# One-hot comparison on a PSUM operand, early contexts in the second transpose bank, another order of loads and casts

## The edit

The copy of the logits to SBUF is gone: the eight largest and their indices are found in the logits in PSUM, and the indices are written to PSUM, beside the logits in bank `t1`. The comparison (`gates_onehot`) then reads its indices from PSUM and the constant from SBUF, and it stands in slot lag 12 (13 before). Bank `t1` is given back by the comparison, not by the copy. The contexts of groups 0 to 6 are accumulated in `t1` and not in `t0`. The small matmuls that spread the weights' largest values go to the third bank of `px`. Loads of x 2 and 3 stand ahead of the expert weights' loads; the expert bias rows are loaded from ScalarE's queue, and the steps that cast the expert weights stand one slot later. The orders of all phases are other ones, and the phase `fill` begins at slot 3 (4 before).

```diff
-EARLY_O, EARLY_K = 4, 10
+EARLY_O, EARLY_K, EARLY_C = 4, 10, 7
...
-    topi=12, gap=12, oh=13, e2=12, ...
+    topi=12, gap=12, oh=12, e2=12, ...
-PREPARE = dict(fold=3, largest=5, top=6, scale=7, raw=8, high=9, mix=9, low=10, use=11)
+PREPARE = dict(fold=4, cast=5, largest=6, top=7, scale=8, raw=9, high=10, mix=9, low=11, use=11)
...
-PHASES = [(0, 'boot'), (4, 'fill'), (9, 'ramp'), (13, 'main'), (33, 'drain'), (41, 'tail')]
+PHASES = [(0, 'boot'), (3, 'fill'), (9, 'ramp'), (13, 'main'), (33, 'drain'), (41, 'tail')]
...
-        logit, top, top_i = sb("logit", [P, 2, T, E]), sb("top", [P, 2, T, 8]), sb("top_i", [P, 2, T, 8], U32)
+        top = sb("top", [P, 2, T, 8])
...
-        ctx_ps = t0[:, 0:P + 1]
+        logit = t1[:, 0:T * E].rearrange("p (t e) -> p t e", t=T)
+        top_i = t1[:, T * E:2 * T * E].bitcast(U32).rearrange("p (t e) -> p t e", t=T)
...
+        def ctx_ps(m):
+            return (t1 if m < EARLY_C else t0)[:, 0:P + 1]
...
             load(0)
             load(1)
+            load(2)
+            load(3)
...
-            load(2)
-            sp.wait_ge(S["folded"], 2)
-            sp.dma_start(we[P - 1:P, :], expert_b...).then_inc(S["w_cast"], 16)
-            sp.dma_start(wr[P - 1:P, :], router_b...).then_inc(S["w_cast"], 16)
...
-                take("t0", (S["csum"], m + 1))
+                take("t1" if m < EARLY_C else "t0", (S["csum"], m + 1))
...
-                take("t1", (S["logit"], m + 1))
+                take("t1", (S["oh"], m + 1))
...
-            def gates_logit(m):
-                dve.wait_ge(S["rout"], m + 1)
-                at_least(dve, S["topi"], m - 1)
-                v.tensor_copy(logit[:, m % 2, :, :], t1[:, 0:T * E].rearrange("p (t e) -> p t e", t=T)).then_inc(S["logit"], 1)
...
-                    last = v.max(top[:, m % 2, t, :], logit[:, m % 2, t, :])
+                    last = v.max(top[:, m % 2, t, :], logit[:, t, :])
...
-                    last = v.max_index(top_i[:, r, t, :], top[:, r, t, :], logit[:, r, t, :])
+                    last = v.max_index(top_i[:, t, :], top[:, m % 2, t, :], logit[:, t, :])
...
             def gates_onehot(m):
                 dve.wait_ge(S["topi"], m + 1)
                 at_least(dve, S["gate"], m - 1)
                 v.tensor_tensor(oh12[:, m % 2, :, :, :], expert_no[:, :, :].rearrange("p (t k) e -> p t k e", t=T),
-                                top_i[:, m % 2, :, 0:2].unsqueeze(3).to_broadcast([P, T, 2, E]), ALU.is_equal).then_inc(S["oh"], 1)
+                                top_i[:, :, 0:2].unsqueeze(3).to_broadcast([P, T, 2, E]), ALU.is_equal).then_inc(S["oh"], 1)
```

More of the change, by code:

```diff
@@ L45 @@
     kmax=1, bound=1, kexp=2, shrink=2, ket=2, ke=2, ctx=2, csum=2, rk=2, cn=2, cturn=2, cnt=2, cv=2, cm=2, mixp=3, mix=3,
-    o=10, st3=10, x2=11, st2=11, xn2=12, x2t=12, hi2=12, lo2=12, rout=12, logit=12, top=12,
-    topi=12, gap=12, oh=13, e2=12, e2p=13, r2=13, gb=13, gc=13, gate=13, experts=14, weigh=14, prod=14, prod3=14,
+    o=10, st3=10, x2=11, st2=11, xn2=12, x2t=12, hi2=12, lo2=12, rout=12, top=12,
+    topi=12, gap=12, oh=12, e2=12, e2p=13, r2=13, gb=13, gc=13, gate=13, experts=14, weigh=14, prod=14, prod3=14,
     sum3=15, pairs=15, ysum=15, y=15, store=16, finish=14,
 )
-PREPARE = dict(fold=3, largest=5, top=6, scale=7, raw=8, high=9, mix=9, low=10, use=11)
+PREPARE = dict(fold=4, cast=5, largest=6, top=7, scale=8, raw=9, high=10, mix=9, low=11, use=11)
 ALL_ON_DVE = 20
@@ L57 @@
     "boot": dict(
[L58 to L64, removed]
+        pe=("mixp qt o x1t experts.0.0 ket kt experts.0.1 experts.1.0 q ctx experts.1.1 prepare experts.2.0 experts.2.1 "
+            "experts.3.0 experts.3.1 x2t cturn rout cv"),
@@ new lines @@
+        act=("cnt e2p hi2 kexp hi1 qtc e2 prod.0 rlog prod3 nmean prod.1 cn rexp prod.2 prepare ke shrink prod.3 qexp"),
+        pool=("ysum xn2 gate gc gb xn1 qn y prepare sum3 gap pairs"),
+        dve=("qsub x2.0 st1.0 x2.1 weigh.0.0 topi st3.0 weigh.0.1 weigh.0.2 mix st2.0 st1.1 lo1 oh weigh.0.3 weigh.1.0 "
+            "prepare weigh.1.1 kmax weigh.1.2 x2.2 qmax weigh.1.3 r2 top bound weigh.2.0 st2.1 weigh.2.1 qsum finish.0 "
+            "weigh.2.2 csum rk weigh.2.3 x2.3 st3.1 cm lo2 qr weigh.3.0 weigh.3.1 weigh.3.2 finish.1 weigh.3.3"),
@@ L65 @@
     ),
     "fill": dict(
[L67 to L73, removed]
+        pe=("experts.0.0 q experts.0.1 qt x1t experts.1.0 experts.1.1 o cv rout prepare experts.2.0 cturn experts.2.1 "
+            "experts.3.0 x2t ket mixp kt ctx experts.3.1"),
@@ new lines @@
+        act=("prod.0 cnt prepare kexp hi1 prod.1 e2p rlog nmean prod3 qexp rexp e2 qtc prod.2 hi2 ke shrink prod.3 cn"),
+        pool=("ysum pairs xn1 qn gc prepare gap xn2 y sum3 gb gate"),
+        dve=("qsum weigh.0.0 oh lo2 x2.0 st1.0 cm qmax st1.1 mix weigh.0.1 st3.0 weigh.0.2 topi top st2.0 qr weigh.0.3 "
+            "qsub x2.1 lo1 finish.0 prepare weigh.1.0 kmax finish.1 r2 bound weigh.1.1 weigh.1.2 weigh.1.3 weigh.2.0 "
+            "weigh.2.1 x2.2 weigh.2.2 weigh.2.3 weigh.3.0 weigh.3.1 st3.1 x2.3 rk weigh.3.2 weigh.3.3 csum st2.1"),
@@ L74 @@
     ),
     "ramp": dict(
[L76 to L82, removed]
+        pe=("qt experts.0.0 x1t q experts.0.1 mixp experts.1.0 experts.1.1 experts.2.0 experts.2.1 experts.3.0 x2t o "
+            "prepare rout ket experts.3.1 kt ctx cturn cv"),
@@ new lines @@
+        act=("qexp qtc hi1 shrink hi2 e2p kexp ke prod3 rlog nmean prod.0 rexp prod.1 prepare cn prod.2 cnt e2 prod.3"),
+        pool=("pairs gb qn gc sum3 xn1 y xn2 gap prepare gate ysum"),
+        dve=("x2.0 x2.1 x2.2 weigh.0.0 st1.0 weigh.0.1 x2.3 weigh.0.2 qsum weigh.0.3 weigh.1.0 st2.0 weigh.1.1 finish.0 "
+            "weigh.1.2 st2.1 weigh.1.3 lo1 qmax weigh.2.0 weigh.2.1 mix finish.1 st1.1 lo2 qr weigh.2.2 st3.0 top "
+            "weigh.2.3 st3.1 weigh.3.0 topi qsub weigh.3.1 weigh.3.2 kmax csum rk r2 prepare oh bound weigh.3.3 cm"),
@@ L83 @@
     ),
     "main": dict(
[L85 to L91, removed]
+        pe=("qt experts.0.0 x1t experts.0.1 experts.1.0 q x2t mixp experts.1.1 experts.2.0 ket o rout ctx experts.2.1 kt "
+            "experts.3.0 cturn experts.3.1 prepare cv"),
@@ new lines @@
+        act=("qtc hi1 kexp prod.0 e2p hi2 qexp prepare ke shrink prod.1 nmean rlog rexp cn prod.2 cnt e2 prod3 prod.3"),
+        pool=("qn prepare xn1 xn2 gb pairs gc ysum gate sum3 y gap"),
+        dve=("prepare x2.0 x2.1 x2.2 x2.3 st1.0 weigh.0.0 st1.1 weigh.0.1 st2.0 weigh.0.2 lo1 weigh.0.3 finish.0 weigh.1.0 "
+            "qmax mix weigh.1.1 r2 qsub weigh.1.2 lo2 weigh.1.3 weigh.2.0 st2.1 qsum st3.0 qr st3.1 top weigh.2.1 csum "
+            "weigh.2.2 rk topi weigh.2.3 weigh.3.0 kmax weigh.3.1 oh weigh.3.2 bound weigh.3.3 finish.1 cm"),
@@ L92 @@
     ),
     "drain": dict(
[L94 to L100, removed]
+        pe=("experts.0.0 prepare mixp x1t qt experts.0.1 experts.1.0 ket q x2t experts.1.1 ctx experts.2.0 o kt cturn "
+            "experts.2.1 rout experts.3.0 cv experts.3.1"),
@@ new lines @@
+        act=("kexp qtc e2p shrink ke prod.0 qexp prod.1 hi2 cn cnt hi1 rlog prod.2 nmean rexp prod3 prod.3 e2 prepare"),
+        pool=("qn xn2 pairs ysum gb xn1 gc sum3 y gap prepare gate"),
+        dve=("x2.0 weigh.0.0 x2.1 finish.0 weigh.0.1 mix x2.2 weigh.0.2 x2.3 weigh.0.3 weigh.1.0 st2.0 weigh.1.1 st1.0 r2 "
+            "qmax weigh.1.2 qsub st2.1 qsum weigh.1.3 csum finish.1 rk st1.1 lo1 weigh.2.0 lo2 weigh.2.1 st3.0 st3.1 "
+            "weigh.2.2 top weigh.2.3 weigh.3.0 qr kmax cm weigh.3.1 prepare topi weigh.3.2 oh weigh.3.3 bound"),
@@ L101 @@
     ),
     "tail": dict(
[L103 to L109, removed]
+        pe=("mixp experts.0.0 q qt cv ctx experts.0.1 experts.1.0 prepare kt x2t experts.1.1 experts.2.0 x1t o rout ket "
+            "experts.2.1 experts.3.0 cturn experts.3.1"),
@@ new lines @@
+        act=("e2p prepare qtc prod.0 hi2 prod.1 prod.2 rlog nmean shrink hi1 ke rexp cn prod.3 cnt kexp e2 qexp prod3"),
+        pool=("qn xn2 pairs gb ysum gc gap y xn1 prepare gate sum3"),
+        dve=("weigh.0.0 x2.0 weigh.0.1 x2.1 weigh.0.2 x2.2 prepare weigh.0.3 weigh.1.0 cm x2.3 weigh.1.1 weigh.1.2 csum "
+            "st1.0 qsum mix lo2 weigh.1.3 kmax weigh.2.0 st2.0 weigh.2.1 st2.1 rk bound st1.1 weigh.2.2 st3.0 top st3.1 "
+            "qr weigh.2.3 finish.0 topi qsub weigh.3.0 r2 weigh.3.1 weigh.3.2 oh weigh.3.3 qmax finish.1 lo1"),
@@ L204, in metaformer_kernel @@
             kt kmax bound shrink kexp ket ke ctx csum rk cn cturn cnt cv cm mixp mix
-            qn qt qtc o x2 xn2 x2t hi2 lo2 rout logit top gap topi oh e2 e2p r2 gb gc gate
+            qn qt qtc o x2 xn2 x2t hi2 lo2 rout top gap topi oh e2 e2p r2 gb gc gate
             expv exps acc prod prod3 pairs ysum sum3 y""".split()
@@ L276, in _ @@
             sp.dma_start(ln_s[:, :], ln_scale.partition_broadcast(P)).then_inc(S["w_in"], 16)
-            load(2)
-            sp.wait_ge(S["folded"], 2)
```

(50 more changed lines are left out.)

## The program it belongs to

```python
# attention; h = 4 heads of 32
q, k, v = split(layernorm(x) @ w_qkv)
q = softmax(q, over the 32 of a head) / sqrt(32)
k = softmax(k, over the 4096 tokens);  v = v / 4096
context = einsum('bnhd,bnhe->bhde', k, v)
o = einsum('bhde,bnhd->bnhe', context, q) @ w_out + b_out
x = x + (o - mean(o)) * rsqrt(var(o) + 1e-5) * ln_scale
# experts
t = layernorm(x)
top_p, top_i = top_k(softmax(t @ router_w + router_b), 2)
top_p = top_p / sum(top_p)
y = t @ expert_w[e] + expert_b[e]        # all 8 experts
x = x + sum over the two of top_p * y[top_i]
```

## Baseline

| | before |
|---|---|
| median of 3 runs | 470.14 us (469.98 to 471.57) |
| profiled execution | 471.29 us |
| its span, slowest core | 469.6 us |
| spans of the 8 cores | 465.3 to 469.6 us |
| VectorE (DVE) busy | 420.9 us, 90% |
| TensorE (PE) busy | 402.8 us, 86% |
| GpSimd (POOL) busy | 358.8 us, 76% |
| ScalarE (ACT) busy | 334.7 us, 71% |

### Its profile

How to read it: one execution, slowest core, us unless ns; L and a number is a source line. 1 busy time by engine, 2 the same in 40 slices (tenths; PEclk the granted TensorE clock), 3 DMA queues, 4 the chain that set the end, 5 groups by cost and what they waited for, 6 DMA issues and landing times.

```text
span 469.6 us, 11055 instructions; the slowest of 8 cores (465.3 to 469.6 us)
## 1 busy us (share of the span) xinstructions
PE 402.8 (86%) x2714; PEld 260.3 (55%) x2714; DVE 420.9 (90%) x1562; ACT 334.7 (71%) x1064; POOL 358.8 (76%) x553
## 2 busy tenths in 40 slices
PE   6667678789999998999989999999999999988683
PEld 5445556666555655666656655555565555544321
DVE  2367769779999999999999999999989999999997
ACT  2366745458878778877879877777888776786763
POOL 6524724447888888889988888888979888786874
PEclk9589989789999999999999999999999999999998
DMA  5422101000111111100111111100000000010001
GB/s 140 102 73 58 53 18 45 22 1 1 47 47 47 45 47 47 45 28 22 45 47 47 45 47 47 45 25 24 24 24 25 23 24 22 29 43 24 24 26 64
DMA packets 12658, 18.93 MB, mean 40 GB/s; under 512 B 1459, under 2 KB 4531, under 8 KB 12596
## 3 DMA queue, kind: packets, MB, share of 16 engines
q1 hardware_dynamic: 12164, 18.04, 12.4%
q10 hardware_dynamic: 432, 0.20, 0.2%
HBM read 9.84 MB, written 8.39 MB: 39 GB/s over the span
## 4 chain that ended last, share of the span: by engine, by line
DVE 37%; PE 26%; issue 22%; ACT 10%; POOL 2%; DMA 1%; DVEq 1%; ACTq 1%; POOLq 0%
DVE acc L964 16%; PE t L319 6%; DVE st L805 5%; PE px L440 4%; ACT prod L572 3%; PE px L442 3%; PE px L441 3%; ACT x1h L471 3%; PE t L365 2%; DVE qmax L843 2%; DVE qsum L857 2%; DVE qe L849 2%; PE pq L402 2%; POOL xn L644 2%; DVE x L831 2%
## 5 line engine op out<-in xcount | busy, mean ns | idle before, releaser
L561 ACT ACTIVATE prod<-px,gate 128x128 f32<-128x128 f32 x512 | 146.2, 376 | 52.4 <-PE px L442 52.2
L440 PE MATMUL px<-we_h,x2h 128*128 128x512 f16 x256 | 97.1, 379 | 32.8 <-ACT prod L572 18.0
L964 DVE SCALAR_TENSOR_TENSOR acc<-px,gate,acc 128x128 f32<-128x128 f32 x324 | 110.0, 339 | 2.6
L442 PE MATMUL px<-we_h,x2l 128*128 128x512 f16 x256 | 97.4, 381 | 0.0
L441 PE MATMUL px<-we_l,x2h 128*128 128x512 f16 x256 | 97.2, 380 | 0.0
L696 POOL TENSOR_TENSOR prod<-prod 128x1280 f32<-128x1280 f32 (+1 forms) x31 | 84.0, 2710 | 1.7 <-ACT prod L561 1.7
L644 POOL TENSOR_SCALAR xn<-xa,nmean,rs 128x128 f32<-128x128 f32 x128 | 55.8, 451 | 36.3 <-ACT rs L521 36.3
L440 PEld LDWEIGHTS px<-we_h,x2h 128*128 128x128 f16 x256 | 24.9, 97 | 69.6 <-issue 54.9
L661 POOL TENSOR_SCALAR xn<-x,nmean,rs 128x128 f32<-128x128 f32 x128 | 55.7, 449 | 3.8 <-ACT rs L521 3.4
L402 PE MATMUL pq<-mix,qt 128*128 128x256 f32 x224 | 53.4, 381 | 0.0
L319 PE MATMUL t<-ident,xn 128*128 128x128 f32 x256 | 42.3, 290 | 8.5 <-POOL xn L644 5.9
(11 more groups left out here) (144 smaller groups left out, 962.8 us busy)
## 6 DMA issues: line engine op xcount, KB each, us to landing
xa<-in_x SPq DMA_DIRECT2D x32, 256.0 KB, 2.8
out<-acc SPq DMA_DIRECT2D x31, 256.0 KB, 2.1
prod<-in_L_ffn_expert_w SPq DMA_DIRECT2D x2, 512.0 KB, 8.5
out<-acc SPq DMA_DIRECT2D x2, 128.0 KB, 1.7
wq<-in_L_conv_w_qkv ACTq DMA_DIRECT2D x3, 64.0 KB, 4.2
wo<-in_L_conv_w_out SPq DMA_DIRECT2D x1, 64.0 KB, 9.2
bo<-in_L_conv_b_out SPq DMA_DIRECT2D x1, 64.0 KB, 8.9
ln_s<-in_L_conv_ln_scale SPq DMA_DIRECT2D x1, 64.0 KB, 9.7
```

The costliest lines, as they stand in the source:

```text
L440: mm(bank, hi, we_h[:, w], start=True, stop=False)
L442: mm(bank, lo, we_h[:, w], start=False, stop=True).then_inc(S["exps" if half else "expv"], 1)
L561: last = af(prod[:, m % 2, e, tile_of(t)], unit_bank(m, 2 * t + 1)[:, e * P:(e + 1) * P], ACT.Copy, scale=gate[:, m % 2, t, HALF + e:HALF ...
L964: v.scalar_tensor_tensor(out=a, in0=unit_bank(m, 2 * t)[:, e * P:(e + 1) * P], scalar=gate[:, m % 2, t, e:e + 1], in1=x2[:, m % X2, tile_o ...
```

## On the chip

Run time went down by 7.8%.

| | before | after |
|---|---|---|
| median | 470.86 us (4 runs) | 434.55 us (4 runs) |
| ratio to before | | 0.922 (0.918 to 0.926) |
| profiled execution | 471.29 us | 433.67 us |
| its span, slowest core | 469.6 us | 431.9 us |
| VectorE busy | 420.9 us, 90% | 400.3 us, 93% |

The kernel is 36 us faster; 450 us was forecast, with 441 as the lower end. Now and then a run shows the cores of one die at a lower clock and takes longer, as one of the four runs after did with 481.5 us: such runs are in no ratio.

A forecast was written before the change was run, and what follows sets the result against it. VectorE was taken to bound the kernel from 140 us on. Gains of 16 us in some 26 later slots, 1 us in earlier routed slots and 3 us in the filling gave 470 - 16 - 1 - 3 = 450 us, range 441 to 459.

The forecast's parts named there:

- Nothing for the new orders: All phases: the sum 470 - 16 - 1 - 3 has no term for the changed orders of the engines' steps.
- 0.6 were forecast: Slots behind 140 us: 0.6 us won in each of some 26 slots, 16 us together.
- The comparison falls from 0.96 to 0.2 us: Slots behind 140 us: 959 ns becomes about 0.2 us with one operand in PSUM, giving back 0.75 us of VectorE's slot.
- TensorE's floor: Slots behind 140 us: TensorE's work, 46.3/50 of 12.8 = 11.8 us, equals VectorE's reduced work, so 0.6 us a slot.
- The early routed slots: Routed slots before 140 us: few and not filled by VectorE, so 1 us.
- The filling gives 3 us by the second bank: Filling: the context leaves pace-setting bank t0 for seven groups, freeing about 0.6 us in each of five slots.
- the earlier loads and later casts nothing: Changed loads of x and casts of expert weights: taken as worth nothing.
- The drain: Last slots, group 20 to 31: counted among the some 26 slots behind 140 us, at 0.6 us each.
- The strongest way to slower: Bank t1, held until the comparison ends, costs TensorE 0.9 us a slot; about 475 us; chance of slower 0.04.

## Afterwards

### Why the prediction was wrong

The direction was right, the time was not: 450 us forecast, 434.55 measured. **The step that failed is the one left out: the new orders of the engines' steps were priced at nothing, and they were worth 16.5 us.** The kernel after with the old orders put back took 451.0 us, 1 us above the forecast.

Two things made the kernel faster, about equally. The comparison left the shadow of GpSimd's long sum of products: moving it alone in the kernel before, with both operands still in SBUF, gave 13.6 us of the 36 (471.8 to 458.2). And the new orders: put into the kernel with the old orders, those of the main phase alone gave 9.7 of their 16.5 us (451.0 to 441.3), by taking away TensorE's waits at the experts' banks. The removed copy, the second bank and the earlier loads gave about 5 in the old orders (456.3 to 451.0).

Stage times below are medians over the eight cores.

- *Nothing for the new orders.* They were in the diff, and the sum priced operand, copy and bank alone. In the steady stage a slot gained 1.26 us where 0.6 were forecast: 0.65 by the comparison's place, 0.49 by the main phase's orders (12.01 to 11.52), about 0.1 by the rest. In the old orders it gained 0.74, so that the 0.6 was near. The other phases' orders gave 2.9 us until image 0's context was masked, 2.4 more until the routing of group 3, and 4.1 from group 20 to 31, of which 1.3 were lost again behind it.
- *The comparison falls from 0.96 to 0.2 us and gives back 0.75 us a slot, because one operand is in PSUM.* The length and the size were right: 0.21 us, and the move alone shortened the slot by 0.65 us. The cause was not: the comparison, with both inputs in SBUF, ended when the GpSimd instruction beside it ended (231.24 and 231.16 us), and it stood beside one of 2.9 us. Moved to the slot's end it took 0.25 us in the steady slots. With the indices put back in SBUF the kernel after took 434.5 and 434.7 us, the same as with them in PSUM. The operand does act beside a longer neighbour: where the moved comparison started inside a GpSimd instruction of 1.05 us, it took 0.52 us from SBUF and 0.22 with the indices in PSUM, and the 11 slots from group 20 to 31 took 112.8 and 110.7 us. No run put it beside the sum of 2.9 us. The Trainium skill, page "SBUF — State Buffer", section "Who interferes with whom", says that a VectorE instruction with two SBUF inputs contends with a GpSimd instruction that reads SBUF, and one with at most one SBUF input, outside VectorE's two-port fast modes, does not. The trace agrees: the length followed the neighbour and not the 64 elements, and with the indices in PSUM it was 0.20 to 0.23 us in every group.
- *TensorE's floor is 46.3/50 of the slot, 11.8 us, and VectorE's work is then as long, so that a slot wins only 0.6 us.* Neither was a floor: the slot became 11.52 us with the same matmuls. This cost the forecast little, as it expected a slot of 12.2 us, still above the floor. A matmul of 512 columns is listed with 379 ns, but the next one starts 0.22 us after it, so the busy sum counts a tail behind each burst and hides short stalls. By the distances between starts, TensorE stood still 15.0 of 140 us in the steady stage before, or 1.4 us a slot; 9.3 us with the comparison moved alone, and 0.4 after. The Trainium skill, page "Perfetto Trace Analysis", section "Identifying the Most-Contended Engine", calls the matmul busy share no good measure of how close a kernel is to its limit. The trace agrees, 11.8 us worked out from it against 11.52 measured.
- *The early routed slots give 1 us.* Between image 0's context and the routing of group 3 the kernel won 5.3 us. Moving the comparison alone won none of it (54.1 us, before 54.0). The new orders gave 4.8, half of it by those of the main phase, and the rest came with the copy, bank and loads.
- *The filling gives 3 us by the second bank, and the earlier loads and later casts nothing.* Image 0's context came 5.0 us earlier, and 2.8 of these were there when TensorE turned its first x (12.2 to 9.4 us). The kernel with the old orders had 2.6 of this, so the loads, casts and what else changed at the start are worth about that and not nothing. Behind that start the filling won 2.2 us (45.7 to 43.5). With all contexts back in the first bank it took 47.9 us, and the kernel after 439.5 us; with the second bank and the old orders it took 45.6. The bank pays only with the new orders.
- *The drain gives 0.6 us a slot.* From group 20 to 31 it gave 5.1 us, 0.46 a slot: close, but by other means than the comparison's place, which gave nothing there (112.8 us in both). The PSUM operand gave 2.1 us, the new orders 2.9.
- *The strongest way to slower, bank `t1` held too long.* It did not come. TensorE's wait for the bank's release by the comparison was 1.8 us in the whole trace, twice.

So the sum without its missing term came out near 451.0 us partly by luck: in the old orders the steady slots and the start gave more than forecast, the second bank and the drain less.

What stays open: which engine's order counts in the main phase; what the removed copy, the second bank and each change of the loads and casts are worth alone; and what sets the 11.52 us of a slot now, with VectorE and TensorE both listed busy through all of it.

### What to carry to other kernels

When a small instruction is long, look at what each other engine is doing at the moment that it ends before explaining it by its operands: here moving it gave 13.6 us, and the new operand behind the move 2 us at most. Judge TensorE's room by the distances between starts of matmuls, not by its busy share. Compare early stages over all cores, since one core's granted clock can shift them by more than the effect. A diff that reorders every engine's work is a change of its own: price it by the waits that the steady slot still holds, here 1.4 us, or widen the range for it.

### What the runs showed of the hardware

The wait beside GpSimd seems also to strike an instruction on one element per partition. In the kernel after, once, early, with its three inputs in SBUF:

```profile
24.06 2.48 DVE L886 SCALAR_TENSOR_TENSOR bound<-kmax,sigma,bound 128x1 f32<-128x1 f32 x1
24.18 2.34 POOL L632 TENSOR_TENSOR prod<-prod 128x1024 f32<-128x1024 f32 x1
26.57 0.78 ACT L482 ACTIVATE ket<-pk,bound,sigma 128x512 f32<-128x512 f32 x1 [3.52 <-DVE bound L886]
```

In the timeline, it ends at 26.54 us, GpSimd's subtraction on the expert weights at 26.52; its usual length in that stage is 0.22 us, and ScalarE, which needed its result, had by then been idle for 3.52 us. In the steady stage of the kernel after it took 0.34 us and 0.19 before, since the new order sets it beside GpSimd's normalisations. At 238.51 us it took 0.41 us and ended with one of them (238.46 + 0.45 = 238.91; 238.92).
